# Moving one-hot matrices to ScalarE, turning rows later and copying the z remainder through DRAM in a DLRM tower

## The edit

The fourth hot chunk of the first group moves from position 4 to position 5 of the order, and its 10 one-hot steps are spread over quads 3 to 9 instead of 3 to 7; its table's last two parts are made after two different quads. One more step of the third hot chunk moves behind the first quad. ScalarE makes every other one-hot matrix of the hot chunks numbered 4 to 11, where it was 4 to 8: 37 instead of 24 in all. Turns of chunks 4 to 8 come one or two quads later. The rest goes to DRAM with one transfer and comes back with four, instead of 16 transfers within SBUF.

```diff
-HOT_IDS = [0, 2, 3, 4]
+HOT_IDS = [0, 2, 3, 5]
-ORDER = BY_SIZE[:FPC] + BY_SIZE[4 * FPC:5 * FPC] + BY_SIZE[FPC:4 * FPC] + BY_SIZE[5 * FPC:]
+ORDER = [f for k in [0, 4, 1, 2, 5, 3, 6, 7, 8, 9] for f in BY_SIZE[FPC * k:FPC * k + FPC]]
...
-ACT_THEN = {(3, 2): 1, (3, 5): 3, (3, 7): 5}
-ACT_FIRST, ACT_LAST = (4, 3), (8, 7)
+ACT_THEN = {(3, 2): 1, (3, 5): 3, (3, 8): 7}
+ACT_FIRST, ACT_LAST = (4, 3), (11, 7)
...
-BEFORE += hot_chunk(0, 2)[:6]
+BEFORE += hot_chunk(0, 2)[:5]
 N_BEFORE = len(BEFORE)
 BEFORE += turn(0, 1)
-place(0, 0, hot_chunk(0, 2)[6:8])
-FIRST_BUILDS = N_BEFORE + 2
+place(0, 0, hot_chunk(0, 2)[5:8])
+FIRST_BUILDS = N_BEFORE + 3
 place(0, 1, hot_chunk(0, 2)[8:])
-place(0, 3, hot_chunk(0, 3)[:2])
-place(0, 5, hot_chunk(0, 3)[2:6])
-place(0, 7, hot_chunk(0, 3)[6:])
-place_pairs(0, 4, 5, hot_chunk(1, 0))
+for _q, _first, _end in [(3, 0, 2), (5, 2, 4), (7, 4, 7), (9, 7, 10)]:
+    place(0, _q, hot_chunk(0, 3)[_first:_end])
+place_pairs(0, 5, 4, hot_chunk(1, 0))
...
-for _c, _q in [(5, 10), (6, 16), (7, 22), (8, 30), (9, 38)]:
+for _c, _q in [(4, 6), (6, 16), (7, 22), (8, 30), (9, 38)]:
     place(0, _q, turn(0, _c))
...
-place_pairs(2, 6, 3, hot_chunk(3, 0))
-place_pairs(2, 9, 3, layer1_steps(1, 2))
+place_pairs(2, 6, 4, hot_chunk(3, 0))
+place_pairs(2, 10, 2, layer1_steps(1, 2))
...
-    for _c, _q in [(4, 4), (5, 9), (6, 15), (7, 21), (8, 29), (9, 38)]:
+    for _c, _q in [(4, 6), (5, 10), (6, 16), (7, 22), (8, 30), (9, 38)]:
         place(_g, _q, turn(_g, _c))
...
+                sp.dma_start(z_rest, z_t[:, REST_SLOT, :]).then_inc(s_rest_out, 16)
+                sp.wait_ge(s_rest_out, 16 * (g + 1))
+                rows_of = z_rest.rearrange("(u k) b -> u k b", u=FPC)[:, 0:REST, :]
                 for r in range(FPC):
-                    for u in range(FPC):
-                        sp.dma_start(z_t[E * r + REST * u:E * r + REST * u + REST, SPREAD_SLOT, :],
-                                     z_t[E * u:E * u + REST, REST_SLOT, :]).then_inc(s_rest, 16)
+                    sp.dma_start(z_t[E * r:E * r + E, SPREAD_SLOT, :], rows_of).then_inc(s_rest, 16)
...
             for n in range(ALL_QUADS):
                 g, q = divmod(n, N_QUADS)
+
                 if n == 2:
-                    last_parts(LATE_CHUNK)
+                    leave(LATE_CHUNK)
+                if n == 3:
+                    last_part(LATE_CHUNK)
```

More of the change, by code:

```diff
@@ L399, in hot_use_of, with dlrm_kernel @@
     return use("hot", HOT_LIST.index((g, HOT_IDS.index(c))))
-def dlrm_kernel(nc, tables, hot_tables, ids, ids_hot, ids_first, ids_half, dense_t, w_int, w1, w1_rest, w1_last, b1, w2,
+def dlrm_kernel(nc, tables, hot_tables, ids, ids_hot, ids_first, ids_half, z_rest, dense_t, w_int, w1, w1_rest, w1_last, b1, w2,
                 b2, w3, out):
@@ L514, in dlrm_kernel @@
         s_rest = sem("s_rest")
+        s_rest_out = sem("s_rest_out")
         s_rows = [sem(f"s_rows{i}") for i in range(GATHER_SLOTS)]
@@ L705, in z_out @@
                     if q == TILE_ENDS[REST_TILE] and g >= 1:
-                        act.wait_ge(s_rest, 16 * FPC * FPC * g)
+                        act.wait_ge(s_rest, 16 * FPC * g)
                     act.copy(z_t[:, z_slot(g, TILE_ENDS.index(q)), :], z_ps[:]).then_inc(s_z_out, 1)
@@ L824, in build, with leave @@
                                   row_no[:HOT_P, kk:kk + 1], None, ALU.is_equal).then_inc(s_hot, 1)
-            def last_parts(c):
+            def leave(c):
                 dve.wait_ge(s_tab[c], 16 * (2 if c == 0 else 1))
@@ L829, in last_parts, with last_part @@
                                   upper_halves(c, stage(c)), ALU.subtract).then_inc(s_left, 1)
+            def last_part(c):
                 dve.wait_ge(s_left, c + 1)
@@ L844, in _ @@
                 if n == 0:
-                    last_parts(0)
+                    leave(0)
+                    last_part(0)
                 if n == OH_SLOTS:
@@ L848, in _ @@
                     places(1, len(GATHER_LIST) - 1)
-                    last_parts(1)
+                    leave(1)
+                    last_part(1)
                 if n == 2 * OH_SLOTS + 4:
-                    last_parts(2)
+                    leave(2)
+                    last_part(2)
                 if not on_act(*HOT_STEPS[n][1:]):
@@ L855, in _ @@
             for n in range(N_BEFORE, FIRST_BUILDS):
-                build(n)
+                if not on_act(*HOT_STEPS[n][1:]):
+                    build(n)
             for n in range(ALL_QUADS):
@@ L914, in layer1 @@
                     assert m == N_M1 - 1 and g < LAST
-                    pe.wait_ge(s_rest, 16 * FPC * FPC * (g + 1))
+                    pe.wait_ge(s_rest, 16 * FPC * (g + 1))
                     for at in range(0, P, E):
@@ L1003, in multiply @@
                 if n in RESTS:
-                    pe.wait_ge(s_rest, 16 * FPC * FPC * (RESTS[n][0] + 1))
+                    pe.wait_ge(s_rest, 16 * FPC * (RESTS[n][0] + 1))
                     for r in range(FPC):
@@ L1069, in _ @@
             add(ALL_QUADS - 1)
-            pe.wait_ge(s_rest, 16 * FPC * FPC * GROUPS)
+            pe.wait_ge(s_rest, 16 * FPC * GROUPS)
             for m in range(N_M1):
@@ L1185 @@
     ids_half = nc.dram_tensor("ids_half", (len(HOT_LIST), FPC * B), FP16).ap()
+    z_rest = nc.dram_tensor("z_rest", (P, B), F32).ap()
     y = nc.dram_tensor("y", (GROUPS * ROW_TILES, P), F32, kind="ExternalOutput").ap()
-    dlrm_kernel(nc, ap["tables"], ap["hot_tables"], ap["ids"], ap["ids_hot"], ap["ids_first"], ids_half, ap["dense_t"], ap["w_int"],
+    dlrm_kernel(nc, ap["tables"], ap["hot_tables"], ap["ids"], ap["ids_hot"], ap["ids_first"], ids_half, z_rest, ap["dense_t"], ap["w_int"],
                 ap["w1"], ap["w1_rest"], ap["w1_last"], ap["b1"], ap["w2"], ap["b2"], ap["w3"], y)
```

## The program it belongs to

```python
def reference(dense_ctx, ids, tbl_0, ..., tbl_39, W_top1, b_top1, W_top2, b_top2, W_top3, L0_rec_W):
    e = stack([tbl_f[ids[:, f]] for f in range(40)], axis=1)          # 2048 x 40 x 32
    I, J = triu_indices(40, k=1)                                       # 780 pairs
    z = einsum('bke,kef,bkf->bk', e[:, I], L0_rec_W, e[:, J])          # W: 780 x 32 x 32
    h = concatenate([z, dense_ctx], axis=1)                            # 796 columns
    h = maximum(h @ W_top1 + b_top1, 0)                                # 512
    h = maximum(h @ W_top2 + b_top2, 0)                                # 256
    return h @ W_top3
```

## Where the time went without the edit

| | |
|---|---|
| time, median of 3 runs | 646.42 us (643.82 to 646.5) |
| the profiled execution | 645.0 us, span 643.2 us, granted clock 0.994 |
| TensorE busy | 610.9 us (95%) |
| VectorE busy | 549.6 us (85%) |
| ScalarE busy | 147.8 us (23%) |
| GpSimd busy | 441.5 us (69%), 448 gathers |
| one-hot on VectorE (L823) | 80, mean 0.729 us |
| one-hot on ScalarE (L739 + L742) | 24, mean 1.948 + 1.858 us |
| first quad's product on TensorE | starts at 28.79 us; the turn ahead of it ends at 27.78 us |
| 300 to 345 us | TensorE busy 42.50 us, granted clock 0.96 |

### One profiled run, no edit

The page is one execution under the profiler, slowest core; times in us unless marked ns, Lnnn a source line. Parts: engine busy times, 40 slices in busy tenths (PEclk is TensorE's granted clock), DMA queues, the critical chain, the costliest instruction groups (busy, mean ns, idle before and its releaser), DMA issues.

```text
span 643.2 us, 13763 instructions
## 1 busy us (share of the span) xinstructions
PE 610.9 (95%) x6028; PEld 168.3 (26%) x6028; DVE 549.6 (85%) x531; ACT 147.8 (23%) x134; POOL 441.5 (69%) x455
## 2 busy tenths in 40 slices
PE   8879999999999999999989999999999998999998
PEld 4323222222222222222222222222222222222222
DVE  7998999989888998899968998888998887788761
ACT  5583666600005501640010000000000000100003
POOL 6777777777777777777777777777777777770000
PEclk9989999999999999999989999999999999999999
DMA  6516200120000010010110000001100000000000
GB/s 208 177 47 227 80 19 13 46 64 14 14 16 14 14 47 15 15 46 12 47 32 14 14 14 14 16 14 21 23 14 15 14 14 15 15 17 17 1 2 1
DMA packets 19996, 22.92 MB, mean 36 GB/s; under 512 B 8776, under 2 KB 16664, under 8 KB 19680
## 3 DMA queue, kind: packets, MB, share of 16 engines
q1 hardware_dynamic: 5440, 14.40, 6.7%
q0 software_dynamic: 14336, 7.37, 6.6%
q10 hardware_dynamic: 160, 0.28, 0.1%
HBM read 20.91 MB, written 0.06 MB: 33 GB/s over the span
## 4 chain that ended last, share of the span: by engine, by line
POOL 64%; issue 20%; PE 15%; DMA 1%; DVE 0%; ACT 0%; DVEq 0%
POOL rows L652 64%; PE u_ps L1022 4%; PE z_ps L1034 4%; PE shared_ps L924 3%; PE shared_ps L930 1%; PE u_ps L930 1%; PE u_ps L924 1%; DMA rows<-tables,ids_sb 0%; DVE prod L873 0%; DMA prod<-ids_first 0%; PE u_ps L1016 0%; PE u_ps L1073 0%; PE shared_ps L1007 0%; ACT h_sb L778 0%; PE shared_ps L938 0%
## 5 line engine op out<-in xcount | busy, mean ns | idle before, releaser
L652 POOL DMA_INDIRECT rows<-tables,ids_sb x448 | 440.7, 984 | 137.8 <-issue 136.2
L873 DVE TENSOR_TENSOR prod<-u_ps,e_t 128x1024 f32<-128x1024 f32 x400 | 470.5, 1218 | 70.9 <-PE u_ps L1022 43.1
L1022 PE MATMUL u_ps<-e_t,w_sb 32*128 32x512 f32 x1440 | 205.8, 641 | 20.7 <-DVE prod L873 16.6
L1034 PE MATMUL z_ps<-prod,ones 128*32 128x512 f32 x1600 | 194.6, 603 | 0.0
L1022 PEld LDWEIGHTS u_ps<-e_t,w_sb 32*128 32x128 f32 x1440 | 56.8, 183 | 158.3 <-DVE prod L873 128.1
L924 PE MATMUL shared_ps<-z_t,w_sb 128*32 128x512 f32 x728 | 87.6, 598 | 0.0
L1034 PEld LDWEIGHTS z_ps<-prod,ones 128*32 128x32 f32 x1600 | 41.7, 109 | 138.0 <-DVE prod L873 72.4
L958 PE MATMUL shared_ps<-onehot,tab 125*32 125x512 bf16 x1074 | 68.3, 381 | 4.2 <-DVE onehot L823 3.3
L823 DVE TENSOR_SCALAR onehot<-idh,row_no 125x2048 bf16<-125x2048 f16 (+1 forms) x80 | 56.4, 729 | 0.0
L708 ACT COPY z_t<-z_ps 128x512 f32<-128x512 f32 x28 | 16.4, 586 | 168.7 <-PE z_ps L1034 168.7
L739 ACT ACTIVATE far<-idh,row_no 125x2048 f16<-125x2048 f16 (+1 forms) x24 | 46.8, 1948 | 14.8 <-PE shared_ps L958 13.9
(11 more groups left out here) (56 smaller groups left out, 100.3 us busy)
## 6 DMA issues: line engine op xcount, KB each, us to landing
rows<-tables,ids_sb POOLq DMA_INDIRECT x448
idh<-ids_half SPq DMA_DIRECT2D x10, 512.0 KB
w_sb<-w SPq DMA_DIRECT2D x1, 1536.0 KB
w_sb<-w_int SPq DMA_DIRECT2D x1, 1152.0 KB, 8.7
z_t<-z_t SPq DMA_DIRECT2D x64, 16.0 KB
w_sb<-w_int SPq DMA_DIRECT2D x1, 896.0 KB, 6.0
w_sb<-hot_tables SPq DMA_DIRECT2D x1, 640.0 KB, 7.5
w_sb<-w_int SPq DMA_DIRECT2D x1, 640.0 KB, 4.1
```

Of the source, the lines that this page charges most:

```text
L652: pool.indirect_dma_start(out=rows[:, slot, t, :], out_offset=None, in_=tables, in_offset=bass.IndirectOffsetOnAxis(ap=ids_sb[:, at:at + 1 ...
L873: dve.tensor_tensor(prod[:, n % PROD_SLOTS, 2 * half:2 * half + 2, :], u_ps[:, bank:bank + 2, :], e_i, ALU.mult).then_inc(s_prod, 1)
L1022: mm = pe.matmul(u_ps[:, half_banks(n, r), :], w_sb[E * r:E * r + E, q * P:(q + 1) * P], e_t[E * r:E * r + E, e_slot(g, QUADS[q][0]), :], ...
L1034: mm = pe.matmul(z_ps[E * unit:E * unit + E, :], ones[:, E - FPC - FPC * pos:2 * E - FPC - FPC * pos], prod[:, n % PROD_SLOTS, unit, :], s ...
```

## Forecast, written ahead of the run

TensorE was taken to bound most of the kernel, VectorE close behind, the row gather late near the end. 2.2 + 1 + 1.5 + 0.5 + 1.5 = 6.7 us, less a shared part: 6 us, or 640.5 us, range 636.5 to 645.

## Timing with the edit

Change in run time: -1.0%.

The kernel after takes 639.43 us (median of 6 runs, 638.45 to 640.79) beside 646.46 us of the kernel before (643.82 to 646.88) in the same session: ratio 0.9898, 95% interval 0.9881 to 0.9914, about 6.6 us. The span of the profiled execution fell from 643.2 to 637.6 us.

The account below looks back on a forecast made before the run.

Parts of the forecast that it names:

- the 1.5 us of the split: Late chunk's two parts, holding VectorE about 3 us before TensorE idles 3.44 us: in two pieces, 1.5 us back.
- The copies through DRAM: 0: Copies of the rest through DRAM end long before they are read, so they were priced at 0.
- The turn, about 1.5 us gained by one quad: Turn that waited 2.3 us for gathered rows comes one quad, about 2.9 us, later: some 1.5 us gained.
- this wait caps all gains ahead of it: The turn's wait for gathered rows near the end also caps the gain ahead of it.
- Fewer matrices on VectorE, 2.2 us plus 1 us of the clock: 13 one-hot matrices moved to ScalarE: 2.2 us of TensorE, plus up to 1 us of clock from 300 to 345 us.
- the price of 0.17 us for each matrix: TensorE time a VectorE matrix costs, from idle times in the stretch holding 16 of them and one without any.
- up to 5 us for that: Gather chain: 13 meetings with VectorE matrices fall away, 1.37 us against 0.94 us a gather, up to 5 us.
- The first group, 0.5 us and 1.5 us: First quad no longer waits for the ScalarE matrix: 0.5 us; late chunk's parts in two pieces: 1.5 us.
- Slower through ScalarE's long matrices: Rival: 3.81 us matrices delay ScalarE's evictions and arrive late, about 0.5 us each of 13, near 650 us; slower 0.07.

## Afterwards

### Why the prediction came out right in time and wrong in its parts

The prediction was 640.5 us with a range from 636.5 to 645 us, faster; measured were 639.43 us, ratio 0.9898 (0.9881 to 0.9914). The way and the size held. The sum that led to them did not, and that its total came so near was luck: of the 5.6 us by which the profiled execution after is ahead at the last quad, 3.5 us come from a stall beside the copies that the sum did not know, and 2.4 us from the turn that waited for rows, where the sum had 1.5 us. The 2.2 us of fewer matrices and the 1.5 us of the split were not there as TensorE's time.

**The main cause.** The kernel before was held by two limits, of which the second hides the first: products that start late while the rest is copied within SBUF (the one of quad 101 starts 2.3 us after its matmuls end in the trace), and turns that wait for gathered rows near the end (2.3 us at quad 171). The change lifts both. With the copies alone sent through DRAM the kernel before gained nothing (1.0001), because the waits for rows grew from 2.3 to 6.2 us. With 12 of 448 gathers left out and the copies kept in SBUF it gained 0.3%, and its trace had no wait for rows but 4.7 us of late products. With the later turns alone it gained 0.34%; with later turns and copies through DRAM together 0.7%. And the kernel after, with only the copies put back into SBUF, lost everything (645.18 us, 0.9998). The step from 0.7% to 1.0% (0.993 to 0.9898, with intervals that just overlap) is what ScalarE's matrices and the first group add together.

**"The copies through DRAM: 0" is the step that failed.** It asked whether the copies land before they are read, and they do either way. The margin is small for one wait it left out, that of ScalarE, which overwrites the copies' source: with the later turns alone this wait ends at 333.2 us for the second group, and ScalarE goes on at 333.74 us. Above all it did not ask what else happens while the copies run. In every trace that shows such a late product (the kernel before, the one with ScalarE's matrices alone, the one with fewer gathers, the kernel after with the copies in SBUF) the 16 copies per group were within SBUF; none of the four traces with copies through DRAM has one. Two traces with copies within SBUF have none either, so it comes in part of the executions. A weaker sign is in all of them: the product of quad 101 starts 0.97 to 2.32 us after its matmuls' end in the six traces with copies within SBUF, and 0.20 to 0.40 us after it in the four with copies through DRAM. The kernel after is 1.0% faster with copies through DRAM than with copies within SBUF.

**The turn, about 1.5 us gained by one quad: right in kind, and small.** In the kernel before the later turns alone gave 2.2 us. In the kernel after, putting the turns back costs 0.34% (ratio 0.9932 beside 0.9898, with intervals that just overlap) and brings 4.6 us of waits. The 2.3 us in the trace before were no measure of the limit: the stall at quad 101 had already used up part of the time that would have been waited, and the kernel before with copies through DRAM, without that stall, waited 6.2 us. That this wait caps all gains ahead of it was said, and held.

**Fewer matrices on VectorE, 2.2 us plus 1 us of the clock: right in place, wrong in way.** Alone they gave 1.3 us. TensorE's idle time from 345 to 480 us did not shrink (4.39 us before, 4.86 us after), so the price of 0.17 us for each matrix, read from that stretch, does not hold. The clock of 0.96 between 300 and 345 us went with the stall beside the copies and not with VectorE's matrices: with only the copies sent through DRAM, and every matrix where it was, it is 1.00. With the matrices moved alone it is 1.00 too, but the product of quad 101 was still late. What the moved matrices did give is the gathers. Those of the turn at quad 171 ended at 540.1 us in the kernel before, at 534.4 us with the matrices moved alone, and at 536.4 us in the kernel after; the prediction had up to 5 us for that. Over all gathers of the kernel before, one that overlaps a VectorE one-hot matrix took 1.152 us in the mean (78 of them), and one that overlaps neither such a matrix nor a turn 0.948 us (348). By the Trainium skill, "GPSIMD Engine Reference", section "Specifications", GpSimd shares its way into SBUF with VectorE and is in contention with VectorE instructions in a two-port mode; the two means agree with that if the one-hot instruction runs in such a mode, which no trace here shows.

**The first group, 0.5 us and 1.5 us: the first came and was not seen to last, the second was not there.** TensorE's idle time of 3.44 us beside the late chunk's parts became two of 1.91 and 1.59 us. The first product starts 0.42 to 0.85 us earlier than in the kernel before in all four traces with the new first group. But by quad 20 they lie from 1.53 us ahead of it to 1.04 us behind (0.47 us ahead in the kernel after), so a lasting gain of 0.5 us can't be told from the scatter. The first group's change alone made the kernel 0.14% slower (1.0014); in its trace the gathers ended 2.1 us later and the turns waited for them, 7.5 us in all.

**Slower through ScalarE's long matrices: did not happen.** In the kernel after TensorE waits for one of ScalarE's matrices once, for 0.8 us.

What stays open is how copies within SBUF make a product late. The ends of matmuls in the trace are modelled, so for most of these waits it can't tell whether TensorE's matmuls themselves were late or only the signal of their end. In one of them about 1 us was the signal: with the copies back in the kernel after, ScalarE goes on 0.09 us before VectorE, although 1.14 us of matmuls lie between the two that they wait for. Nor was it tried which property of the copies matters: that both ends lie in SBUF, that they are 16, or that they are small (16 KB each).

### What to carry to other kernels

Where two limits lie one behind the other, removing the first alone can show nothing (1.0001 here): look in the trace of that run for the wait that grew, and take both away before a change is given up as worth 0. A wait of 2 us near the end of a long chain is only what is left of it after the stalls ahead, not its size. For a transfer off the critical path ask also what runs beside it: many small copies within SBUF cost more by what they made late than by their own landing, and the spread of the runs (6.0 us in 12 runs with them, 2.3 us in 6 without) was a sign of it.

### What the runs showed of the hardware that was not expected

- Near the end of a burst of 16 copies of 16 KB within SBUF, one issued about every 0.67 us, VectorE and ScalarE can go on 1.6 to 3.5 us after the modelled end of the matmul they wait for. All seven late products start between 0.6 us before and 2.3 us after the start of the last copy's issue. The four bursts of the kernel before had one late product, those of the other three kernels two each.
- After TensorE's idle time of 1.84 us there the granted clock was at half, 1.2 of 2.4 GHz, from 332.1 to 335.5 us, and 16 matmuls that take 1.92 us elsewhere took 3.51 us. With ScalarE's matrices moved alone TensorE was idle 2.95 us at quad 142 and the clock stayed full, so idle time of this length does not always bring it.
- GpSimd's gathers, not TensorE's or VectorE's work, were the second limit: 448 of them at 1.29 us from one to the next in the mean end at 580.1 us in the kernel before, and the turn that waits for the gather ending at 540.1 us comes at quad 171 of 200.
